# Attention laps of a fused transformer kernel: POOL's output root, DVE's output step and the next z in another order

## What was changed

POOL computes the output norm of row e inside the expert norm of row f, between the variance and its root. DVE runs the output step right behind the mask, then the scaled context, then the next row's z and the expert rows' lo part. ACT works on the expert rows after Q's copy and exponentials, and copies V ahead of the expert rows' turned copy. PE turns the expert rows after the keys instead of before the output product. In the last lap, the parts of the gate's second maximum stand further back on DVE.

```diff
@@ -556,7 +556,7 @@
                 own.wait(v)
                 pool.tensor_tensor(r2[:, k, :], e2o[:, k, :], mhalf[:, 0:NT], ALU.pow).then_inc(r2_ready, 1)
 
-            def expert_norm(b, k):
+            def expert_norm(b, k, between=None):
 
                 pool.wait_ge(st1_ready, b + 1)
                 st, vi = st1[:, k, :, :], h1v[:, k, :, :]
@@ -569,6 +569,8 @@
                 own.inc(pool.tensor_tensor(vi[:, 2, :], st[:, :, 1], st[:, :, 4], ALU.add))
                 own.wait(v + 1)
                 v = own.inc(pool.tensor_tensor(vi[:, 1, :], vi[:, 1, :], vi[:, 0, :], ALU.add))
+                if between:
+                    between()
                 own.wait(v)
                 v = own.inc(pool.tensor_tensor(vi[:, 0, :], vi[:, 1, :], mhalf[:, 0:NT], ALU.pow))
                 own.wait(v)
@@ -585,11 +587,11 @@
             for m in range(FIRST_LAP, 0):
                 a, e, f = m + 9, m + 6, m + 5
                 if f >= 0:
-                    expert_norm(f, f % 2)
+                    expert_norm(f, f % 2, lambda: output_norm(e, e % 2))
+                elif e >= 0:
+                    output_norm(e, e % 2)
                 if a + 3 < B:
                     centred(a + 3)
-                if e >= 0:
-                    output_norm(e, e % 2)
                 if a + 3 < B:
                     roots_of(a + 3)
                 if a + 2 < B:
@@ -840,25 +842,25 @@
                     exp_k(a, a % 2)
                 if m == -1:
                     act.preload_act_table(ACT.Gelu)
-                if f >= 0:
-                    ez_of(f, f % 2)
-                    ez_hi(f, f % 2)
                 if d >= 0:
                     q_turned(d, d % 2)
                 if a < B:
                     exp_q(a, a % 2)
+                if f >= 0:
+                    ez_of(f, f % 2)
+                    ez_hi(f, f % 2)
                 if a + 2 < B:
                     z_hi(a + 2, a % 2)
                 if m == -1:
                     gate(0)
                 if 0 < a and a + 1 < B:
                     z_turned(a + 1, (a + 1) % 2)
+                if a < B:
+                    copy_v(a, a % 2)
                 if f >= 0:
                     expert_z_turned(f)
                 if m == -1:
                     copy_gates(0)
-                if a < B:
-                    copy_v(a, a % 2)
 
             def copy_sum(b):
                 act.wait_ge(y_done, b + 1)
@@ -1345,23 +1347,24 @@
                     head_out(6)
                 if c >= 0:
                     v_total[c] = softmaxes(c, c % 2)
+                if c >= 0:
                     masked_context(c, c % 2)
-                if m == -1:
-                    v = second_max(0, v)
-                if f >= 0:
-                    expert_z_lo(f, f % 2)
-                if a + 2 < B:
-                    z_of(a + 2, a % 2)
+                if e >= 0:
+                    scaled_output(e, e % 2)
                 if c >= 0:
                     scaled_m(c, c % 2, v_total[c])
                 if m == -1:
-                    v = second_hot(0, v)
+                    v = second_max(0, v)
+                if a + 2 < B:
+                    z_of(a + 2, a % 2)
+                if f >= 0:
+                    expert_z_lo(f, f % 2)
                 if e >= 0:
-                    scaled_output(e, e % 2)
+                    residual_moments(e, e % 2)
                 if a + 2 < B:
                     z_lo(a + 2, a % 2)
-                if e >= 0:
-                    residual_moments(e, e % 2)
+                if m == -1:
+                    v = second_hot(0, v)
                 if m == -2:
                     take_logits(0)
                 if m == -1:
@@ -1783,12 +1786,11 @@
                     q_transposes(d, d % 2)
                 if c >= 0:
                     context(c, c % 2)
+                if c >= 0:
                     projected_context(c, c % 2)
                 if a == 1:
                     head(7)
                 keep_clock(c)
-                if f >= 0:
-                    expert_z_transposes(f, f % 2)
                 if m == -1:
                     keep_clock(c)
                 if d >= 0:
@@ -1797,6 +1799,8 @@
                     head(5)
                 if a + 1 < B:
                     keys(a + 1, (a + 1) % 2)
+                if f >= 0:
+                    expert_z_transposes(f, f % 2)
                 if m == -1:
                     pe.wait_ge(late_weights, 4)
                     pe.wait_ge(m_ready, B)
```

## The computation

```python
z = layernorm(h)                                   # h: (8, 512, 64)
xn = rmsnorm(z, g_pre)
q, k, v = split(xn @ w_qkv)                        # 4 heads of 32
k, v = concat([mem_k, k]), concat([mem_v, v])      # 4 memory columns
q = softmax(q, axis=head_dim) * 32 ** -0.5
k = softmax(k, axis=tokens)
context = einsum('bhdn,bhen->bhde', k, v)
out = einsum('bhde,bhdn->bhen', context, q)
h = h + rmsnorm(out @ w_out + b_out, g_out) + z
xn = layernorm(h) * gamma + beta
logits = xn @ Wr + br                              # top 2 of 8 experts, softmax of the two
h = h + sum_e gate_e * (gelu(xn @ W1[e] + b1[e]) @ W2[e] + b2[e])
```

## The kernel as it stood

| | before |
|---|---|
| median of 2 runs | 425.06 us (424.31 to 425.82) |
| profiled execution, its own time | 426.03 us |
| span of its trace | 424.2 us |
| PE busy | 390.7 us (92%) |
| DVE busy | 350.7 us (83%) |
| ACT busy | 326.6 us (77%) |
| POOL busy | 270.8 us (64%) |
| laps with expert rows | about 275.5 to 326.3 us of the span |

### Its profile

How to read it: one execution, slowest core, us unless ns; L and a number is a source line. 1 busy time by engine, 2 the same in 40 slices (tenths; PEclk the granted TensorE clock), 3 DMA queues, 4 the chain that set the end, 5 groups by cost and what they waited for, 6 DMA issues and landing times.

```text
span 424.2 us, 6325 instructions
## 1 busy us (share of the span) xinstructions
PE 390.7 (92%) x1989; PEld 313.5 (74%) x1989; DVE 350.7 (83%) x819; ACT 326.6 (77%) x558; POOL 270.8 (64%) x436
## 2 busy tenths in 40 slices
PE   5799879999999999999999989888887988999995
PEld 2587568888888888888888868677665756776883
DVE  4886679888988889888889889888777779999885
ACT  1263588999999998888977854667866989988994
POOL 0574787778777879778776556686534666435452
PEclk9998999999999999999999999999999999999999
DMA  6800001222212230222212000000000000000001
GB/s 213 336 2 0 2 21 32 49 50 51 40 35 51 50 53 26 50 51 50 42 35 51 1 0 2 1 2 2 0 0 2 1 2 13 14 13 12 14 13 25
DMA packets 15849, 14.94 MB, mean 35 GB/s; under 512 B 9796, under 2 KB 10568, under 8 KB 15560
## 3 DMA queue, kind: packets, MB, share of 16 engines
q1 hardware_dynamic: 15816, 14.54, 14.2%
HBM read 13.42 MB, written 1.11 MB: 34 GB/s over the span
## 4 chain that ended last, share of the span: by engine, by line
PE 64%; DVE 16%; ACT 13%; issue 3%; POOL 2%; DMA 1%; SPq 0%; DVEq 0%; ACTq 0%
PE ps L1440 56%; PE ps L1463 4%; ACT hid L870 4%; ACT w_all L876 3%; ACT ezf L805 2%; DVE hid L1382 1%; DVE hh L1233 1%; DVE stats L950 1%; PE ps L1471 1%; DMA xn<-in_w_f 1%; DVE x L1382 1%; ACT scratch L866 1%; DVE x L969 1%; ACT scratch L770 1%; ACT hid_lo L826 1%
## 5 line engine op out<-in xcount | busy, mean ns | idle before, releaser
L684 ACT ACTIVATE hid<-ps,b_fold 128x512 f32<-128x512 f32 x128 | 84.0, 682 | 21.2 <-PE ps L1440 20.8
L1024 DVE TENSOR_TENSOR hid_lo<-hid,hid_hi 128x1024 fp32r<-128x1024 f32 x64 | 78.7, 1230 | 25.3 <-ACT hid_hi L689 25.1
L1440 PE MATMUL ps<-xn_hi,w_all 128*128 128x512 f32 x256 | 87.4, 402 | 0.6 <-DVE xn_lo L1019 0.6
L1440 PE MATMUL ps<-hid_hi,w_all 128*128 128x512 f32 x256 | 85.0, 393 | 0.0
L689 ACT ACTIVATE hid_hi<-hid 128x1024 fp32r<-128x1024 f32 x64 | 67.9, 1061 | 2.0
L1440 PEld LDWEIGHTS ps<-xn_hi,w_all 128*128 128x128 f32 x256 | 48.4, 189 | 10.8 <-issue 0.9
L1440 PEld LDWEIGHTS ps<-hid_hi,w_all 128*128 128x128 f32 x256 | 48.1, 188 | 9.9
L1440 PE MATMUL ps<-xn_lo,w_all 128*128 128x512 f32 x128 | 50.0, 390 | 0.0
L1440 PE MATMUL ps<-hid_lo,w_all 128*128 128x512 f32 x128 | 49.8, 389 | 0.0
L870 ACT ACTIVATE hid<-ps,eb_fold 128x512 f32<-128x512 f32 x64 | 44.1, 689 | 0.2
L1440 PE MATMUL ps<-hid_hi,ew 128*128 128x512 f32 x128 | 41.8, 409 | 0.9 <-ACT hid L870 0.5
(11 more groups left out here) (229 smaller groups left out, 902.6 us busy)
## 6 DMA issues: line engine op xcount, KB each, us to landing
rstd_row<-roots SPq DMA_DIRECT2D x29, 256.0 KB, 3.8
hh<-in_tokens SPq DMA_DIRECT2D x8, 256.0 KB, 7.8
hid<-in_w SPq DMA_DIRECT2D x1, 1024.0 KB, 7.1
rstd_row<-in_w SPq DMA_DIRECT2D x1, 1024.0 KB, 10.1
out<-hh SPq DMA_DIRECT2D x7, 128.0 KB, 2.0
ew_raw<-in_expert_w SPq DMA_DIRECT2D x1, 512.0 KB, 9.7
roots<-rstd SPq DMA_DIRECT2D x29, 2.0 KB, 1.4
ew_raw<-in_expert_w SPq DMA_DIRECT2D x1, 256.0 KB, 9.9
```

The lines of the kernel that those rows point to most:

```text
L684: act.activation(hid[:, j % 2, f, :], bank[f], ACT.Gelu, bias=b1_fold[:, j // B * F + f:j // B * F + f + 1]).then_inc(gelu_done, 1)
L1024: dve.tensor_tensor(hid_lo[:, j % 2, 2 * p:2 * p + 2, :], hid[:, j % 2, 2 * p:2 * p + 2, :], hid_hi[:, j % 2, 2 * p:2 * p + 2, :].bitcast( ...
L1440: return pe.matmul(out, lhsT, rhs, start=start, stop=stop)
```

## Expected

It took a loop through ACT's turned z, PE's keys and K's copy as the bound, about 8.2 us; plus 1 us (laps 0.1 + 0.1 + 0.6, logits 0.5, less a little) gave 426.0 us, range 421.5 to 429.0.

## Measured

New time over old: 1.011, so slower.

The changed kernel takes 430.14 us (median of 11 runs, 428.96 to 435.87) against 426.05 us before (10 runs): a ratio of 1.011, 95% interval 1.008 to 1.014. It is slower by 4.1 us, and above the range of the prediction, which ended at 429.0 us.

The account below looks back on a forecast made before the run.

Parts of the forecast that it names:

- Direction and ring: Whole kernel and attention laps: almost no change, leaning slower; keys wait for the turned z, loop about 8.2 us as before.
- the 1 us per lap: PE's output product could start about 1 us sooner, but this is not collected, since the keys need the turned z.
- Two terms of its loop: K's copy to turned z, 4.96 us of ACT work; keys to K's next copy, 2.7 us instead of 2.2.
- The early laps: Early laps lose up to 0.3 us each, as the next z waits behind the scaled context on DVE.
- its sum: Plus 1 us: 0.1 + 0.1 + 0.6 for laps, 0.5 for logits, less a little for the first output step.
- POOL's root: On POOL the output root delays the expert root by about 1.5 us; ACT then waits some 0.4 us for it.
- the loop that was forecast at 8.2 us: Attention laps: 4.96 + 2.7 + 0.4 + 0.1 us for the semaphore, about 8.2 us, as before.
- The logits: The first logits come some 0.5 us later, as expert rows end later.

## Review

### Why the prediction was wrong

Main cause of the measured 4.1 us: two of the moves. On DVE the next row's z behind the scaled context costs about 2.2 us, and on POOL the output norm ahead of the expert root about 2.4 us, each to within 2 us. With z alone put back the kernel took 427.95 us, with POOL's order alone put back 427.77 us, and with both 426.10 us, the time of the kernel before (ratio 1.0004, interval 0.998 to 1.003).

- **Direction and ring: right.** The prediction said that the output step would leave PE's path and that the 1 us per lap would not be collected, because the keys wait for the turned z. That is what the trace shows: the output product starts without waiting for the output step, and right behind it the keys wait 0.79 us for ACT. Two terms of its loop came out: from the keys to K's next copy 2.69 us (2.7 forecast), and from K's copy to the turned z, without the wait, 5.05 us (4.96 forecast). With both costly moves put back, what is left of the change makes no difference that shows (426.10 us).
- **The early laps: the step that failed most.** The prediction gave the next z behind the scaled context "up to 0.3 us" a lap, 0.6 us in its sum, as a delay of that z; it priced no idle time of DVE. The laps from m = -8 and -7 (the laps are numbered m = -9 to -1) grew by 1.04 and 0.80 us. DVE is nearly full in them (12.48 us busy of 13.70 us between 257.6 and 271.3 us before; PE's 12.66 us hold spare products). There z had filled the time in which PE projects the context, and the scaled context the time in which ACT makes the high part. Behind the scaled context, z leaves both idle: 0.65 us where it was 0.32, and 0.48 us where it was none. In the lap from m = -7, at full clock, that is 0.8 us. In the lap from m = -8 some is clock: it began at 0.51 of full speed (255 to 258 us), and with z put back and the clock low there too it took 7.09 us, still 0.27 us more than before. With z put back alone the kernel took 427.95 us; moved alone in the kernel before, z cost 2.3 us.
- **POOL's root: right in kind, too small.** The prediction had POOL's output root delay the expert root by about 1.5 us and ACT wait 0.4 us for the shift. Measured from the expert norm's variance, the expert root starts 2.1 us later than before, and ACT waits 0.79 us. The delay is not only the output root's own time: POOL also idles 0.89 us for the output sum. That sum comes late, since the output squares stand behind the expert rows' turned copy on ACT, and that copy now comes behind the keys. So the loop that was forecast at 8.2 us took 8.58 us. In the laps from m = -5, -4 and -3 the sum predicted 0.2 us and 1.08 us was lost.
- **The logits: too small.** It forecast 0.5 us; the lap from m = -2, in which K's copy stands behind the logits, grew by 1.33 us (8.56 to 9.89). The expert rows start 2.98 us behind the memory columns, where it was 1.10 us; from there to the logits it takes 3.83 us and not 4.38 us. The difference of the two, 1.33 us, is the whole growth of that lap. With both costly moves put back the lap took 9.01 us, 0.45 us more than before: about the 0.5 us that was forecast. The rest goes with those moves.
- **The clock: not in the sum.** In the profiled execution of the changed kernel the granted clock was 0.53 of full speed from 316.7 to 323.8 us; in that of the kernel before it was 1.00 through these laps. Over the runs, executions of the kernel before with a clock of 0.985 to 0.989 took 427.6 us in the median (5 runs), and those of the changed one 430.0 us (6 runs): 2.4 us apart. At 0.994 and more it was 424.9 us (15 runs) against 428.96 us (one run): 4.0 us apart. But the mean clock of a run does not price its time: with both costly moves put back, three runs at 0.985 to 0.986 took 425.6 to 426.6 us, less than the kernel before at the same clock. So a part of the 4.1 us may go with the clock, and no run shows how much. With both moves put back the median clock was still only 0.989, and the loss was gone. Filling two idle stretches of PE ahead of the fall with spare products left the time at 429.96 us.

These are the windows of the changed kernel around both falls (stretch, length, busy us and count by engine, granted clock, DMA):

```profile
253.00:258.00 5.00, 4.70 (x28) 4.27 (x29) 4.89 (x19) 1.59 (x6) 3.43 (x6) 0.70 0.01 3
258.00:311.00 53.00, 44.79 (x306) 37.79 (x305) 41.87 (x140) 34.75 (x96) 33.42 (x72) 1.00 0.00 1
311.00:316.70 5.70, 3.98 (x31) 3.12 (x29) 2.24 (x10) 2.51 (x7) 1.06 (x6) 0.98 0.00 0
316.70:323.80 7.10, 6.72 (x25) 5.61 (x25) 6.42 (x27) 3.81 (x8) 3.44 (x9) 0.53 0.01 2
```

PE was busy 4.0 of 5.7 us before the fall, and then 95% of the time with a third fewer matmuls per microsecond. The busy share rises because each takes longer. As an estimate from the two low rows, 4.70 us times 0.30 and 6.72 us times 0.47 make 4.6 us of busy time that the full clock would have saved; the kernel before had a fall of its own elsewhere (0.83 from 25 to 35 us, 9.58 us busy, 1.6 us). That is most of the 3.9 us more of PE in the page, which come at the same number of matmuls. The Trainium skill, "TensorE: Matmul & The Clock Gate", section "What's actually happening", knows two levels of the clock, 1.2 and 2.4 GHz. The stretch at 0.53 is nearly all at the lower one, half of full speed, which agrees.

### What to carry to other kernels

In a program where each engine has a fixed order, a move that shortens one wait is worth what the next wait on the same engine leaves of it; look for the instruction that stands next in line and ask what it needs. An instruction that seems only to fill may be covering another engine's round trip (here z covered PE's projection, and the scaled context ACT's high part): before it is moved, look at what that leaves idle. And two independent chains on one engine are best run in the order in which their inputs come: the root whose variance was ready went behind one whose input was still being made, and the wait travelled round the whole lap (a lap of 8.58 us where it was 8.19 us).

### What was not expected of the hardware

The granted clock was under 0.99 in 9 of 11 runs of the changed kernel and in 6 of 27 of the kernel before (medians 0.985 and 0.995), at the same number of matmuls. With POOL's order alone changed it was 0.96 to 0.97 in all four runs, which took 441.26 us, 15.6 us more than before. In that kernel's profile it was near 0.50 in five stretches (254.0 to 261.5 us, 277.0 to 281.5, 287.4 to 291.0, 301.0 to 304.5 and 323.0 to 335.0; granted 0.50 to 0.62), four of them where the laps had grown from between 8.0 and 8.6 us to between 9.2 and 12.9 us. Ahead of three of these falls PE had been busy 0.77 of 2.50 us (285.0 to 287.5), 1.27 of 3.00 us (296 to 299) and 4.40 of 7.50 us (314.5 to 322). The one of these laps at full clock throughout grew by 1.0 us. So a wait of PE's can cost more than its length when the clock falls behind it; how much of the 15.6 us that was, no run here shows exactly.
